# Long convolution: each tile of Toeplitz rows in four transfers of 32 rows, without their zeros

## The edit

Each tile is now loaded in four transfers, one for each block of 32 partitions. Block g leaves out the first 128 - 32 (g + 1) values of each row (96, 64, 32 and 0), all of them zeros. GpSimd writes those parts of both tiles with zero, once, at the start of the stage; no later transfer touches them. TensorE waits for these six memsets and counts four transfers a tile.

```diff
     CG, TILES = 16, 4
+    PARTS, ROWS = 4, 32
...
+    emptied = st.sem("emptied")
...
-                rows = bass.AP(kpad.tensor, it.i * (CG * (LP + S)) + 1, [[1, P], [LP + S, CG], [1, S]])
-                sp.dma_start(toep[it.p][:], rows).then_inc(t_in[it.p], 16)
+                for g in range(PARTS):
+                    skip = P - ROWS * (g + 1)
+                    rows = bass.AP(kpad.tensor, it.i * (CG * (LP + S)) + 1 + g * ROWS + skip, [[1, ROWS], [LP + S, CG], [1, S - skip]])
+                    sp.dma_start(toep[it.p][g * ROWS:(g + 1) * ROWS, :, skip:S], rows).then_inc(t_in[it.p], 16)
...
+        @block.gpsimd
+        def _(pool):
+            for p in two:
+                for g in range(PARTS - 1):
+                    pool.memset(toep[p][g * ROWS:(g + 1) * ROWS, :, 0:P - ROWS * (g + 1)], 0.0).then_inc(emptied, 1)
...
                     if half == 0:
-                        pe.wait_ge(t_in[it.p], 16 * (it.h + 1))
+                        pe.wait_ge(emptied, 2 * (PARTS - 1))
+                        pe.wait_ge(t_in[it.p], 16 * PARTS * (it.h + 1))
```

## The program it belongs to

```
powers = jnp.exp(dtA[:, :, None] * jnp.arange(L))
K = 2.0 * jnp.einsum('dn,dnl->dl', dC, powers).real
...
y = jnp.fft.irfft(xf * Kf.T[None], n=n, axis=1)[:, :L]      # n = 2 L, xf and Kf are rfft of x and K
return y + x * D_skip
```

## Baseline

| what | value |
|---|---|
| median of 3 runs | 5223.78 us |
| the profiled execution, its own time | 5188.26 us |
| its span | 5186.4 us |
| TensorE busy, of the span | 4608.4 us (89%) |
| granted TensorE clock, mean | 0.954 |
| first load of a tile issued, first convolution | 4210.1, 4218.3 us |
| last matmul of the convolutions starts | 4318.2 us |
| stretch 4230 to 4318 us: TensorE busy, clock, DMA share | 76.66 of 88 us, 0.96, 0.97 |
| a memset of GpSimd, 120x512 f32, and one of 128x256 f32, in other stages | 518 ns, 317 ns |

### Its profile

One profiled execution on the slowest core, in us unless ns is written; L12 is line 12 of the kernel. 1 busy time (PEld: TensorE's weight loads), 2 busy tenths in 40 slices (PEclk: granted clock), 3 DMA queues, 4 the chain that ended last, 5 costly groups with the idle time before them and its releaser, 6 DMA issues. The chain is left out here.

```text
span 5186.4 us, 91951 instructions
## 1 busy us (share of the span) xinstructions
PE 4608.4 (89%) x32540; PEld 3595.6 (69%) x32540; DVE 3310.9 (64%) x9688; ACT 1996.0 (38%) x4150; POOL 1812.4 (35%) x2248
## 2 busy tenths in 40 slices
PE   6888767788898799979996999999999967999978
PEld 4666545557687688857774888888888834777845
DVE  6999689987555233168883777777777743444344
ACT  3544345554344232235552333333333322222234
POOL 2222134443255233055540233333333212556522
PEclk9999889999899899989998999999999988999989
DMA  4666511115322322132222100001110054222233
GB/s 114 144 142 146 119 50 50 50 54 164 111 58 40 92 70 68 50 80 72 72 63 73 33 30 30 30 30 30 30 32 28 22 179 165 90 86 92 71 95 110
DMA packets 329713, 397.17 MB, mean 77 GB/s; under 512 B 66021, under 2 KB 289994, under 8 KB 318506
## 3 DMA queue, kind: packets, MB, share of 16 engines
q1 hardware_dynamic: 315946, 366.04, 24.8%
q0 software_dynamic: 13312, 25.25, 2.1%
HBM read 297.64 MB, written 93.55 MB: 75 GB/s over the span
## 5 line engine op out<-in xcount | busy, mean ns | idle before, releaser
L2535 PE MATMUL fa_h<-fa_xnT,fa_w 128*128 128x256 f32 x2048 | 485.8, 383 | 0.0
L2547 PE MATMUL fa_y<-fa_w,fa_hT 128*128 128x256 f32 x2048 | 462.5, 379 | 0.0
L2535 PEld LDWEIGHTS fa_h<-fa_xnT,fa_w 128*128 128x128 f32 x2048 | 382.5, 190 | 71.2 <-issue 13.2
L2547 PEld LDWEIGHTS fa_y<-fa_w,fa_hT 128*128 128x128 f32 x2048 | 386.8, 190 | 65.0 <-issue 14.8
L2414 ACT ACTIVATE fa_hT<-fa_h,fa_b 128x256 f32<-128x256 f32 x512 | 215.0, 471 | 544.4 <-PE fa_h L2535 482.5
L423 DVE TENSOR_REDUCE a_mx<-a_score 128x16 f32<-128x1920 f32 x128 | 275.9, 2155 | 54.6 <-PE a_score L607 54.6
L1019 PE MATMUL f_c_ps<-f_hs,f_diag 64*64 64x256 f32 x3072 | 207.8, 422 | 80.5 <-DVE f_hs L878 80.5
L2921 ACT ACTIVATE m_hT<-m_h,m_b 128x256 f32<-128x256 f32 x256 | 107.5, 471 | 403.8 <-PE m_h L2958 403.8
L1561 PE MATMUL r_h<-r_xnT,r_rw 128*128 128x256 f32 x1024 | 247.6, 391 | 0.7 <-ACT r_xnT L1511 0.7
L128 POOL TENSOR_SCALAR a_rs<-a_mv 128x2 f32<-128x2 f32 x96 | 21.2, 220 | 620.3 <-DVE a_mv L122 618.1
L1862 ACT ACTIVATE e_hT<-e_h,e_b 128x256 f32<-128x256 f32 x256 | 107.5, 471 | 335.9 <-PE e_h L1916 335.9
(11 more groups left out here) (453 smaller groups left out, 11195.1 us busy)
## 6 DMA issues: line engine op xcount, KB each, us to landing
a_floor<-a_lowest SPq DMA_DIRECT2D x64, 960.0 KB, 8.4
cv_toep<-kernels SPq DMA_DIRECT2D x16, 2048.0 KB, 9.5
x<-a_xo SPq DMA_DIRECT2D x96, 256.0 KB, 4.3
f_xb<-x SPq DMA_DIRECT2D x64, 256.0 KB, 2.8
f_xres<-x SPq DMA_DIRECT2D x64, 256.0 KB, 3.0
a_xb<-x SPq DMA_DIRECT2D x64, 256.0 KB, 3.2
e_w<-in_L_ffn_ew SPq DMA_DIRECT2D x16, 1024.0 KB, 7.3
a_cb<-in_ctx SPq DMA_DIRECT2D x96, 90.0 KB, 2.0
```

The costliest lines, as they stand in the source:

```text
L2535: last = pe.matmul(h_ps[j % 2][:, c, :], w1[:, e, k, f:f + P], xnT[it.p][:, k, :], start=k == 0, stop=k == KD - 1)
L2547: last = pe.matmul(bank[:, t * D:(t + 1) * D], hT[e % 2][:, k, t * P:(t + 1) * P], w2[:, e, k, :], start=k == 0, stop=k == KE - 1)
```

## On the chip

The kernel now needs 0.71% more time.

The changed kernel took 5266.07 us, the median of 6 runs (5261.38 to 5281.13), beside 5227.27 us before (6 runs, the three given above among them, 5214.22 to 5240.68): the ratio is 1.0071, with a 95% interval of 1.0059 to 1.0082, some 39 us slower.

The account below looks back on a forecast made before the run. The prediction took the tile loads to bound the long convolution: at 7.3 us a tile, the middle of 4.9 and 9.7, they take 117 us instead of 96, 21 us more, so 5245 us, 8 in 10 between 5208 and 5278.

Parts of the forecast that it names:

- The loads set the pace of the stage: Long convolution: loads bound it at 6.0 us a tile, TensorE close behind at 5.52; faster loads return about 12 us at most.
- 81% of the bytes and as many packets: Tile loads of the long convolution: a tile shrinks to 1.70 MB, 81%, but keeps 2,048 packets, in four transfers.
- The rate of a transfer to 32 partitions: Tile loads: the deciding term, between 4.9 and 9.7 us a tile, taken as 7.3 us, 21 us more in all.
- the lower bound: Tile loads: a quarter of the rows takes writes at half the rate, 175 GB/s, 9.7 us a tile.
- Transfers of one queue don't fill each other's gaps: Tile loads: the four transfers run one after another in one queue and aren't expected to fill each other's gaps.
- The memsets end before the first tile and cost nothing: Start of the convolution stage: six memsets, about 6 us, end before the first tile lands at 8.2 us; no cost.
- The strongest way to the other side: Tile loads: the rate stays with the bytes, the 12.1 us of waits mostly go, kernel 5213 us; no chance of its own.

## Looking back

### Why the prediction was right, and which term was too small

The main cause of the slowdown: each of the four transfers writes 32 adjacent partitions, and such a transfer moves 195 GB/s, where one over all 128 partitions moves 350. So a tile took longer (8.86 us from one convolution to the next, 6.39 before) although it had 19% fewer bytes. Four transfers of the same number of whole rows show it: with 32 adjacent rows each the stage took 178.5 us, with every fourth row each 110.2 us, beside 108.1 before. When 32 adjacent rows were written but read from the places of every fourth row, it took 178.5 us again, so the written partitions decide. The packet records give 51 ns for 1 KB before and 93 ns after.

- *The loads set the pace of the stage, and TensorE is close behind, so that faster loads could give back 12 us at most.* Right. The loads filled the engines before and after (102% and 113% of 16), TensorE's waits for tiles grew from 12.1 to 39.3 us, and when the two halves of the partitions were loaded in two queues, at 283 GB/s together and with 19% fewer bytes than before, the stage was only 4.3 us shorter than before (103.8 us) and the kernel no quicker that one could measure (ratio 1.0000, 0.9990 to 1.0009).
- *81% of the bytes and as many packets.* Right: 27.3 MB for 33.6. The bytes count: whole rows in the same four blocks made the stage 30 us longer. The shorter rows are a gain in themselves; the way they were cut cost more.
- *The rate of a transfer to 32 partitions: between 350 and 175 GB/s, taken in the middle, 7.3 us a tile, 117 us in all, 21 us more.* This is the term that was mis-sized. It is 195 GB/s, close to the lower bound, 8.7 us a tile: 16 x 1.704 MB / 195 GB/s = 140 us, with 8 us at the ends 148.1 us, 40.0 us more; the timed runs say 39 us. (Put into the prediction's own sum, 140 of 96, the measured rate gives 44 us: before, the tiles came 6.39 us apart and not 6.0, as some loads waited for a convolution.) The direction held, with a chance of only 0.52 on it, and the amount was almost double the 21 us. A midpoint of two bounds is a guess: the case that the lower bound stood for, half the rate, was nearly the whole truth. That the measured 5266 us still lay within 5208 to 5278 is in part luck: the prediction's lower bound of the rate, 16 x 9.7 us, would have ended near 5283 us, outside its own range.
- *Transfers of one queue don't fill each other's gaps.* Nearly right: with blocks of the lower and the upper half in turn in one queue the rate was 201 GB/s and the stage 141.9 us, while the same blocks in two queues ran at 283 GB/s.
- *The memsets end before the first tile and cost nothing.* Both held in the changed kernel, only the size was off: they took 8.1 us, not 6. Beside them VectorE's first two gathers took 3.68 us instead of 1.98, and TensorE's work ahead of the first convolution ended 10.6 us after the first load was issued, 7.8 before: it began 1.0 us later, and its second half, the reversal of the second 16 channels, took 3.75 us at a granted clock of 0.50 (1.2 GHz) instead of 1.95 at 1.00. In the changed kernel this just hides behind the first tile, whose bytes alone need 8.7 us: the first convolution started at 11.0 us, having waited 0.4 us. With two queues it doesn't hide: the first convolution followed that work without a wait, 10.5 us after the first load was issued, 8.2 before.
- *The strongest way to the other side, a rate that stays with the bytes.* It didn't happen for blocks of 32 or 64 adjacent rows in one queue, whatever the length of the pieces. With the two halves in two queues TensorE's waits for tiles did shrink, to 7.5 us, but the kernel took 5221.27 us beside 5220.25 before, so no 12 us came back.

The granted clock fell to 0.86 in the stage (0.95 before) and TensorE was busy 11.8 us longer. The runs don't show it as a cause of its own: the queue was full from 4275 to 4385 us, and the clock went down as TensorE's waits for tiles went up, from 0.95 with 12.1 us of them to 0.86 with 39.3 and to 0.80 with 57.9, in the kernel that loads whole rows in blocks of 32.

The Trainium skill, page "SBUF — State Buffer", section "Door 1: The DMA port swizzle", says that partitions 0 to 63 reach eight of sixteen ports, 64 to 127 the other eight, and that 64 adjacent partitions get what 32 get. The runs agree in the pattern: 194 GB/s for blocks of 32, 193 for blocks of 64, some 350 in most slices for every fourth row. In the size they don't reach the 218 GB/s that the page has as the asymptote, though the loads followed each other without a gap, and stay near the 189 and 196 GB/s that it has as measured at 1 MiB; by the 218, an estimate, a tile would have taken 7.8 us, measured were 8.7. The same page, section "Can I just issue two DMAs to hit both halves?", says no, with 6% gained. With both halves in one queue the runs agree (3%, 201 GB/s to 195); with one half in each of two queues they don't: 283 GB/s, 45% more. The measurement decides.

### What to carry to other kernels

Before a load is cut by partitions, ask which partitions each piece writes: here blocks of 32 or 64 adjacent partitions, in one queue, moved at 55% of the rate of a transfer over all 128, and cutting away 19% of the bytes doesn't pay for that. If it has to be cut, let every piece take rows from the whole range (every fourth row: full rate), or load the two halves in two queues. A cut along the free dimension, which keeps all 128 partitions in every piece, wasn't tried here. And a busy DMA engine isn't a fast one: the DMA engines' share was higher at 195 GB/s (113%) than at 350 (102%), so read GB/s and the time of a packet beside the share.

### What the runs showed that was not expected

- 64 adjacent partitions take writes no faster than 32 (193 and 194 GB/s), and a 1 KB packet to adjacent rows takes 93 ns instead of 51.
- Transfers in one queue gain little even when neighbours write different halves (201 GB/s), but in two queues, one for each half, they gain much (283 GB/s).
- The length of the pieces, 640 to 1,024 bytes or all of 1,024, didn't matter to the rate of adjacent rows (195 and 194 GB/s): a packet took 60 ns with 640 bytes and 93 ns with 1,024.
- Gathers of VectorE were slower beside memsets of GpSimd: the first two took 3.68 us beside the six memsets, 3.25 in the kernel with two memsets (the loads in blocks of 64), and 1.97 to 1.98 in the kernels without any. The Trainium skill, page "SBUF — State Buffer", section "Who interferes with whom", has copies of VectorE among the operations that can take the port pair it shares with GpSimd, the other then waiting. The gathers' times agree with it; whether the memsets were slowed too isn't shown, and no run here took the memsets away alone.
